# Another order of work in the feed-forward stage: transpositions, last batch's projection and its layernorm

## The diff under test

In `finish`, the first two batches are transposed and split before the first widening, and those of batch b + 1 follow the widening of batch b. The projection of batch 3 moves behind the narrowing of batch 0. Its layernorm is taken up inside the split of batch 2, before block 4; the reciprocal follows before block 6, and the normalization moves from VectorE to GpSimd. The sums of the narrowing are added up in two halves, with a split of transposed rows between. The wait for the last stores of the attention moves from GpSimd at the end of `attention` to SyncE at the start of `finish`.

```diff
@@ attention: end of GpSimd's list @@
-                for stored in out_stored:
-                    pool.wait_ge(stored, B * NG // 2 * 32)
@@ finish: SyncE @@
+                for stored in w["out_stored"]:
+                    sp.wait_ge(stored, B * NG // 2 * 32)
                 sp.dma_start(sums[:, :], sums_d[LAST, :, :].rearrange("h s -> (h s)").rearrange("(p c) -> p c", p=P)).then_inc(sums_in, 16)
@@ finish: GpSimd @@
-                for b in range(1, B):
-                    add_b2(b)
-                for b in range(B):
+                add_b2(1)
+                add_b2(2)
+                pool.wait_ge(rstd_ready, 1)
+                for t in range(QT):
+                    nc.gpsimd.tensor_scalar(xn_last[:, t, :], x1_last[:, t, :], mean_var[:, t, 0:1], rstd[:, t, 1:2],
+                                            ALU.subtract, ALU.mult).then_inc(xn_ready, 1)
+                add_b2(3)
+                store(0)
+                store(1)
+                for b in range(2, B):
                     store(b)
@@ finish: ScalarE @@
                 split_xT(0)
+                split_xT(1)
                 for b in range(B):
-                    if b + 1 < B:
-                        split_xT(b + 1)
...
                         if f:
                             round_mid(n - 1)
+                        if (b, f) == (2, 4):
+                            act.wait_ge(var_ready, 1)
+                            nc.scalar.activation(rstd[:, :, 0], rstd[:, :, 0], ACT.Sqrt).then_inc(std_ready, 1)
                     round_mid(b * FC + FC - 1)
-                    if b == 1:
-                        act.wait_ge(var_ready, 1)
-                        nc.scalar.activation(rstd[:, :, 0], rstd[:, :, 0], ACT.Sqrt).then_inc(std_ready, 1)
+                    if b and b + 1 < B:
+                        split_xT(b + 1)
@@ finish: VectorE, layernorm() @@
-                    layernorm_scales(nc, v, mean_var, rstd, var_ready, std_ready, ln_step, 2 * QT + 1, 0)
-                    for t in range(QT):
-                        nc.vector.tensor_scalar(xn_last[:, t, :], x1_last[:, t, :], mean_var[:, t, 0:1], rstd[:, t, 1:2],
-                                                ALU.subtract, ALU.mult).then_inc(xn_ready, 1)
+                    nc.vector.tensor_scalar(rstd[:, :, 0], mean_var[:, :, 1], LN_EPS, None, ALU.add).then_inc(var_ready, 1)
@@ finish: VectorE, split_h(b) @@
                     for f in range(FC):
                         n = b * FC + f
+                        if (b, f) == (2, 4):
+                            layernorm()
+                        if (b, f) == (2, 6):
+                            v.wait_ge(std_ready, 1)
+                            nc.vector.reciprocal(rstd[:, :, 1], rstd[:, :, 0]).then_inc(rstd_ready, 1)
                         v.wait_ge(gelu_ready, n + 1)
@@ finish: VectorE @@
-                def add_up(b):
+                def add_up(b, tiles):
...
-                    for t in range(QT):
+                    for t in tiles:
...
+                split_xT(1)
                 for b in range(B):
-                    if b + 1 < B:
-                        split_xT(b + 1)
+                    split_h(b)
                     if b == 1:
                         scale_heads()
-                    split_h(b)
-                    if b == 1:
-                        layernorm()
                     if b:
-                        add_up(b - 1)
-                add_up(B - 1)
+                        add_up(b - 1, (0, 1))
+                        if b + 1 < B:
+                            split_xT(b + 1)
+                        add_up(b - 1, (2, 3))
+                add_up(B - 1, range(QT))
@@ finish: TensorE @@
                 transposes(0)
+                transposes(1)
                 for b in range(B):
-                    if b + 1 < B:
+                    widen(b)
+                    if b and b + 1 < B:
                         transposes(b + 1)
-                    widen(b)
+                    if b:
+                        narrow(b - 1)
                     if b == 1:
                         project()
-                    if b:
-                        narrow(b - 1)
                 narrow(B - 1)
```

More of the change, by code:

```diff
@@ L318, in attention @@
         scored, exps, summed, out_kept = sem("scored"), sem("exps"), sem("summed"), sem("out_kept")
-        out_stored = [sem("out_stored0"), sem("out_stored1")]
+        out_stored = w["out_stored"]
         max_scored, max_taken, wait_carrier = sem("max_scored"), sem("max_taken"), sem("wait_carrier")
@@ L1195, in _ @@
                         play(PLAN[b + 1], False)
[L1198 to L1203, removed]
 RING_H = 4
@@ L1236, in finish @@
         scaled, projected, xb_ready, x1_ready = sem("scaled3"), sem("projected"), sem("xb_ready3"), sem("x1_ready3")
+        rstd_ready = sem("rstd_ready")
         ln_step, var_ready, std_ready, xn_ready = sem("ln_step3"), sem("var_ready3"), sem("std_ready3"), sem("xn_ready3")
@@ L1484, in gated_cross_attention_block @@
         w["w2T"] = w["kf"][:, :, :].bitcast(BF16).rearrange("p a s -> p (a s)").rearrange("p (f d) -> p f d", f=FC)
+        w["out_stored"] = [es.enter_context(nc.semaphore(f"out_stored{n}")) for n in (0, 1)]
         w["x3"] = w["kst0"][:, :].bitcast(F32)[:, 0:(B - 1) * QT * D].rearrange("p (b c) -> p b c", b=B - 1)
```

## The computation

```python
# B, S, D = 4, 512, 256; ctx (4, 1601, 256); 16 heads of 16; hidden F = 1024
x = x + tanh(g_xattn[0]) * attention(layernorm(x), ctx, ctx, mask, Wq, bq, Wk, bk, Wv, bv, Wo, bo)
n = layernorm(x)                                         # (x - mean) / sqrt(var + 1e-5)
h = gelu(n @ binarize(w1).T + b1)                        # exact gelu
x = x + tanh(g_ffn[0]) * (h @ binarize(w2).T + b2)       # binarize: row mean of |w|, times sign(w)
```

## Where the time went without the edit

| | |
|---|---|
| median of 3 runs | 1023.49 us (1021.64 to 1025.28) |
| profiled execution, its own time | 1020.54 us |
| its span | 1018.7 us |
| busy over the span: PE, DVE, ACT, POOL | 86%, 70%, 56%, 27% |
| feed-forward stage, first transposition to last matmul | 900.45 to 1013.34 us |
| idle stretches of TensorE in it that end with a wait for another engine, after its first widening | 4.19 us (to 928.28), 4.94 us (to 948.65), 2.53 us (to 974.48) |
| layernorm of batch 3 on DVE: first instruction, first normalization | 942.55 us, 946.88 us |
| last stores of the attention, from issue to landing (median) | heads 2.5 us, sums 2.0 us |

### One profiled run, no edit

How to read it: one execution, slowest core, us unless ns; L and a number is a source line. 1 busy time by engine, 2 the same in 40 slices (tenths; PEclk the granted TensorE clock), 3 DMA queues, 4 the chain that set the end, 5 groups by cost and what they waited for, 6 DMA issues and landing times. The chain is left out here.

```text
span 1018.7 us, 16080 instructions
## 1 busy us (share of the span) xinstructions
PE 871.4 (86%) x4883; PEld 363.1 (36%) x4960; DVE 716.6 (70%) x2488; ACT 565.9 (56%) x1044; POOL 275.1 (27%) x342
## 2 busy tenths in 40 slices
PE   4268489999995898999989999999888998868887
PEld 2125244343232343432324433322222333334556
DVE  1559288778884676878857776888688881369774
ACT  2200255666664556667645566766576767747440
POOL 9317134424100444141014343210000142060100
PEclk9569699999997999999989999999799999979999
DMA  7454932123814321238153110570701400020001
GB/s 244 121 145 86 166 112 75 48 63 91 133 25 97 116 81 48 61 75 143 32 114 115 33 41 7 109 138 2 184 5 50 150 15 12 1 75 1 21 22 42
DMA packets 50751, 78.97 MB, mean 78 GB/s; under 512 B 13245, under 2 KB 40001, under 8 KB 49217
## 3 DMA queue, kind: packets, MB, share of 16 engines
q1 hardware_dynamic: 45480, 67.37, 28.1%
q0 software_dynamic: 2528, 7.25, 2.1%
q10 hardware_dynamic: 2648, 3.20, 1.0%
HBM read 58.04 MB, written 19.55 MB: 76 GB/s over the span
## 5 line engine op out<-in xcount | busy, mean ns | idle before, releaser
L820 DVE CUSTOM_DVE_ANT_0 junk<-ps,bias 128x401 bf16<-128x401 f32 (+1 forms) x1024 | 535.0, 573 | 172.5 <-PE ps L1129 168.6
L782 ACT ACTIVATE probs<-ps 128x512 f32<-128x512 f32 (+1 forms) x832 | 446.2, 601 | 276.0 <-PE ps L1152 214.7
L1129 PE MATMUL ps<-kst,qst 112*128 112x401 bf16 (+1 forms) x1024 | 347.4, 345 | 42.6 <-DMA qst<-qparts_d 16.8
L1152 PE MATMUL ps<-qst,kst 128*128 128x512 bf16 (+1 forms) x759 | 289.9, 387 | 36.1 <-issue 13.5
L1169 PE MATMUL ps<-probs,vals 128*32 128x512 f32 (+1 forms) x1664 | 223.7, 610 | 3.0 <-ACT probs L782 3.0
L1129 PEld LDWEIGHTS ps<-kst,qst 112*128 112x128 bf16 x1024 | 100.5, 98 | 316.0 <-DVE cmax L820 231.8
L1152 PEld LDWEIGHTS ps<-qst,kst 128*128 128x128 bf16 (+1 forms) x832 | 83.5, 101 | 137.4 <-ACT probs L782 62.9
L820 DVE DVE_READ_ACCUMULATOR2_ANT cmax<- 128x1 f32 x1024 | 84.3, 82 | 0.0
L632 POOL TENSOR_SCALAR kp<-kf 128x512 bf16<-128x512 f32 (+1 forms) x31 | 41.2, 1328 | 144.6 <-ACT kf L746 123.4
L643 POOL DMA_DIRECT2D heads_d<-outs x16 | 9.9, 621 | 222.4 <-DVE outs L835 222.4
L1169 PEld LDWEIGHTS ps<-probs,vals 128*32 128x32 f32 (+1 forms) x1664 | 32.9, 108 | 63.5 <-issue 39.6
(11 more groups left out here) (148 smaller groups left out, 646.0 us busy)
## 6 DMA issues: line engine op xcount, KB each, us to landing
kst<-kparts_d SPq DMA_DIRECT2D x30, 400.2 KB
kparts_d<-kp SPq DMA_DIRECT2D x108, 64.0 KB
qst<-qparts_d SPq DMA_DIRECT2D x96, 64.0 KB
kst<-kparts_d SPq DMA_DIRECT2D x30, 200.1 KB
c_s<-in_ctx_dram SPq DMA_DIRECT2D x11, 512.0 KB, 4.1
m_s<-in_mask_BxSxS_ik_dram SPq DMA_DIRECT2D x12, 401.0 KB, 4.6
m_s<-in_mask_BxSxS_ik_dram SPq DMA_DIRECT2D x12, 399.5 KB, 4.7
heads_d<-outs POOLq DMA_DIRECT2D x16, 256.0 KB, 2.5
```

Of the source, the lines that this page charges most:

```text
L782: nc.scalar.activation(probs[0:r, tile % PR, h, :], ps[0:r, BANK_S + n % RING_S, :], ACT.Exp, scale=SCALE).then_inc(exps, 1)
L820: nc.vector.tensor_tensor_reduce(junk[:, n % RING_C, 0:cn], ps[:, BANK_C + n % RING_C, 0:cn], bias[:, b % 2, qt, c0:c0 + cn], 1.0, LOWEST, ...
L1129: nc.tensor.matmul(ps[:, BANK_C + n % RING_C, 0:cn], qst[g][0:MAX_ROW, h, qt * P:(qt + 1) * P], kst[g][0:MAX_ROW, h, c0:c0 + cn], start=Tr ...
L1152: last = nc.tensor.matmul(ps[0:r, bank, :], kst[g][:, h, kt * P:kt * P + r], qst[g][:, h, :], start=True, stop=not mixed)
```

## Expected

In the last 118 us, the feed-forward stage, TensorE and VectorE were taken to limit by turns, so TensorE's idle time counts. Gains of 10.4 us against losses of 10.7 us gave +0.3 us: 1023.8 us, range 1017.5 to 1029.5.

## Timing with the edit

The edit cost 0.71% of the run time.

The kernel after takes 1029.47 us (median of 10 runs, 1026.3 to 1036.7) against 1023.65 us for the kernel before (10 runs): a ratio of 1.0071, 95% interval [1.0043, 1.0099]. It is slower by 0.7%. (The ratio goes by the means of the runs, 1029.97 against 1022.74 us; the medians lie 5.8 us apart.) The profiled execution took 1030.14 us, with a span of 1028.3 us; GpSimd is busy for 282.3 us (275.1 before), the other engines within 6 us of what they were.

A forecast was written before the change was run, and what follows sets the result against it.

The forecast's parts named there:

- GpSimd's four normalizations: End of the layernorm chain ahead of the last batch's transposition: about 3.2 us, from 2.76 us for a like addition.
- The start of the stage: Start of the feed-forward stage: GpSimd's 4.79 us wait for its last two stores moves to SyncE; 2.0 us gained.
- The second widening: Second widening on TensorE: the 4.19 us wait for gelu behind batch 2's transposed copy goes; a net 4.0 us gained.
- The first narrowing: First narrowing on TensorE: its 4.94 us wait behind the layernorm shrinks to about 3 us; 1.9 us gained.
- The narrowing of batch 1: Narrowing of batch 1 on TensorE: loses its wait, like that of the first narrowing; 2.5 us gained.
- The wait for the layernorm: Last batch's transposition: layernorm chain ends 19.2 us behind the start of a 10.3 us widening; TensorE idles some 9 us.
- The slower clock after a long idle stretch: TensorE after the idle stretch ahead of the last batch's transposition: the clock costs perhaps 1.7 us more.
- The case named for slower: Stage's start not released earlier and GpSimd's normalizations at twice their estimate: about 1029 us; chance of slower 0.28.

## Looking back

### Why the prediction was wrong

The prediction was 1023.8 us, no difference, within 1017.5 to 1029.5 us. The kernel took 1029.47 us, 0.7% slower, just within that range. The path was right: TensorE was to lose, ahead of the last batch's transposition, about what it gained elsewhere. Two terms of the sum were wrong. GpSimd's four normalizations were priced at 3.2 us and took 7.07 us, and a gain of 1.9 us in the first narrowing came to 0.1 us. In the two profiles the stage loses 6.1 us where 0.3 us was forecast: 3.4 us of the difference are the longer wait ahead of that transposition, 1.8 us the first narrowing, 0.3 us the start of the stage, 0.3 us what follows the wait.

**Main cause.** TensorE idles 12.42 us ahead of the last batch's transposition, because that waits for a layernorm which begins four blocks into batch 2's split on VectorE, goes on behind two more, and ends with four normalizations on GpSimd that take 7.07 us; the narrowing of batch 1 stands behind the transposition in TensorE's list and waits with it. From the start of batch 2's widening to the start of batch 3's the kernel needs 37.05 us, 25.21 us before: +11.84 us, against gains of 5.7 us elsewhere. With only the normalizations taken back to VectorE (1.38 us for all four) the wait was 6.65 us, the stretch 30.76 us, and the kernel as fast as the one before (1022.49 us, ratio 1.0002 [0.9971, 1.0033]). With only the layernorm put ahead of the split the wait was gone, the stretch 30.80 us and the ratio 1.0002 [0.9978, 1.0025]. So either change alone takes back 6.3 us of the 11.8 us; the two do not add up as separate shares, and no run has both. With the normalizations on VectorE, the 5.55 us that are left are 4.12 us more of waiting than before and 1.76 us of the transposition behind it, less 0.33 us in the rest of the stretch.

**The start of the stage, 2.0 us gained.** The step: GpSimd's wait for its last stores moves to SyncE, so the other engines start earlier. Right: TensorE's idle time ahead of the stage fell from 7.13 to 5.47 us, and is 5.47 or 5.48 us in every run of the new order.

**The second widening, 4.0 us gained.** The step: batch 2's transposed copy no longer stands ahead of the gelu on ScalarE, for which this widening waited 4.19 us. Right: the time from the first transposition to the end of that widening fell from 34.40 to 30.44 us.

**The first narrowing, 1.9 us gained.** The step: its wait of 4.94 us behind the layernorm shrinks to about 3 us. Wrong in what it is worth. The wait shrank as forecast, to 3.33 us, but nothing of that reached the end: the second half of the narrowing ran 8.34 us instead of 6.83 us, with a granted clock of 0.64 instead of 0.78 in that stretch. TensorE, idle from 938.95 us on, was at a granted clock of 0.50 from about 941.5 to 948.3 us; in the kernel before, idle from 943.71 us on, from about 948.2 to 951.6 us. So some 6.0 us of this half ran at half clock instead of 2.9 us. Why the clock fell sooner in a shorter wait is not shown. From the end of the second widening to the start of the third it is 21.46 us against 21.55 us.

**The narrowing of batch 1, 2.5 us gained.** Right: its wait of 2.53 us for the end of the split is gone, since the wait for the layernorm lies ahead of it.

**The wait for the layernorm, about 9 us lost.** The main step that failed. The chain up to the last transposition was counted from the start of batch 2's widening. Four blocks of the split ahead of the layernorm were put at 7.8 us and took 7.82 us; statistics and square root at 3.9 us, and took 3.8 us; two blocks with a table load at 4.3 us, and took 3.96 us. GpSimd's four normalizations were put at 3.2 us and took 7.07 us. With 3.2 us in their place the wait of 12.4 us would have been about 8.5 us (an estimate), close to the 9 us forecast.

The price came from an addition of the same shape on GpSimd, four in 2.76 us. That row fails twice as a measure. It is another operation: a normalization, which subtracts and multiplies by two scalars per row, takes 1.22 us even when VectorE stands idle, where the addition takes 0.72 us. And that addition ran while VectorE worked through the layernorm's own operations, and was no slower than with VectorE idle (2.77 us), while the normalizations run beside VectorE's split, whose subtractions read two operands from SBUF. The first two ran beside the split and took 2.34 and 2.32 us; the last two ran when VectorE had ended and took 1.22 us each. So of the 3.9 us above the price, about 1.7 us are the other operation and 2.2 us VectorE's work beside it (estimates). With the layernorm ahead of the split the order was the other way round, and so were the times: 1.22 and 1.24 us for the two with VectorE idle, then 1.90 and 1.99 us for the two beside the split. The same addition beside the split took 6.69 us instead of 2.76 us, in the run with the normalizations on VectorE.

The Trainium skill says in "GPSIMD Engine Reference", section "8. Key points", that GpSimd shares its SBUF interfaces with VectorE and contends with VectorE instructions "in a 2-port perf mode or with two SBUF inputs". The trace agrees: 2.34 us for a normalization beside such subtractions against 1.22 us with VectorE idle.

**The slower clock after a long idle stretch, 1.7 us lost.** The total is about right, by luck. The transposition behind the 12.42 us ran at a granted clock of 0.50 and took 1.97 us instead of 1.04 us; the narrowing behind it took 12.52 us where its two halves take 10.8 us at full clock, but the kernel before had lost as much in the same narrowing (7.08 us for a half of 5.40 us). So the clock cost about 1 us more than before. The sum left out another 1 us: before, one of the two transpositions from batch 2's on ran while TensorE would have waited in any case (batch 1's widening began 12.31 us behind batch 0's with it and 12.11 us without), and now both take TensorE's time.

**The case named for slower** was that the stage's start would not come earlier and that the normalizations would take twice their estimate, for 1029 us. The second half came true (7.07 against 3.2 us), the first did not, and the gain that failed to come in the first narrowing made up for it; that 1029 us was met is luck.

**What two other orders showed.** The layernorm at the head of the split lets the transposition go at once, but the split starts behind the square root and its table and takes 15.7 us instead of 13.3 us, with GpSimd working beside its first half, so the narrowing of batch 1 waits 4.60 us for its end. The transposition behind that narrowing fills the wait with work, but then the last widening waits 3.10 us for the split of the transposed rows: 32.21 us in all and a ratio of 1.0033 [1.0001, 1.0065]. Whether any order of this stage beats the one before stays open.

### What to carry to other kernels

Work moved to GpSimd is priced from a row of the same operation that ran beside the same work on VectorE; a row of another operation, taken beside VectorE's layernorm, was here too low by a factor of 2.6 (2.76 against 7.07 us). Before a chain of small steps is threaded through another engine's loop, count when its last step ends against when its consumer gets there, and look at what stands behind that consumer in its engine's list: a narrowing that needed nothing of the layernorm waited 12.42 us with it. A shorter wait is not yet a gain: the first narrowing waited 1.6 us less, and the matmuls behind the wait took 1.5 us more at a lower granted clock.

### What the runs showed of the hardware

The contention of GpSimd and VectorE is large, and either of the two can pay for it: four additions of 128x256 float32 on GpSimd took 2.76 us or 6.69 us, and a VectorE subtraction of 128x512 float32 0.68 us or 1.21 us, by what the other engine did. With the normalizations on VectorE, the per-operation times of that GpSimd addition reached from 0.72 to 4.19 us:

```profile
L1262 POOL TENSOR_TENSOR xb<-x,b_s x4: 722/950/4185, 969.5 to 975.4; 128x256 f32<-128x256 f32 x4
```

The longest is the first, from 969.46 us on, and VectorE's subtractions beside it kept their time:

```profile
970.23 0.69 DVE L1383 TENSOR_TENSOR hrest<-h,hT 128x512 f32<-128x512 f32 x1
```

With the layernorm ahead of the split it was VectorE that paid: its subtractions took 1.21 us while the four additions took 4.03 us. What decides which of them pays, these runs do not show.

In the kernel after, the normalizations show the same spread (view of that line: ns min/median/max); the longest of 2.34 us is the first, beside the split, where VectorE's subtractions again keep their 0.68 us, and the last starts at 975.6 us, behind VectorE's last operation (972.79 to 974.27 us):

```profile
L1274 POOL TENSOR_SCALAR xn<-x,mean_var,rstd x4: 1218/1768/2337, 969.7 to 975.6; 128x256 f32<-128x256 f32 x4
```

On VectorE one of these normalizations takes 0.35 us (1.38 us for four), so GpSimd alone is 3.5 times slower at it, and beside the split up to 6.8 times.
